# One transformer layer on 8 cores: weight loads issued by ScalarE in place of SyncE

## The chip, the cores and the metric

The kernel runs on the 8 cores of one Trainium2 chip. Every core works on its own two sequences and no core talks to another. The metric is the device time of the slowest core, in microseconds (us).

The engines of a core are TensorE (PE in the rows; PEld its weight loads), VectorE (DVE), ScalarE (ACT), GpSimd (POOL) and SyncE (SP). SP computes nothing: here it waits on semaphores and issues transfers (DMAs). An engine name with a q behind it (SPq, ACTq) is that engine's instruction queue: its waits and its DMA issues.

## The reference

For each of 16 sequences of 2048 tokens with 1024 channels:

```python
xn = layernorm(x)
K, Q, V = split(xn @ W_kqv.T)               # 16 heads of 64
Q, K = rope(Q), rope(K)
attn = softmax(causal(Q @ K.T / 8)) @ V
xr = mu_r * xn + (1 - mu_r) * shift(xn)      # shift: the token before
xk = mu_k * xn + (1 - mu_k) * shift(xn)
ffn = sigmoid(xr @ W_r.T) * (square(relu(xk @ W_k.T)) @ W_v.T)
y = x + attn @ W_o.T + ffn
```

## The kernel before

A core works through 8 blocks (NBLK) of 512 tokens: four blocks (J = 0 to 3) of its first sequence, then four of its second. A block of a larger J attends to more keys (512 to 2048), so blocks 0 and 4 have the shortest softmax rows and blocks 3 and 7 the longest.

Each block has the same parts. First the projections: K and Q (16 output tiles n of 8 matmuls each, L444), then V (16 tiles m, L456), which ACT evacuates to `vtok` (L777). VectorE applies the rotary maps, and GpSimd adds the rotated halves by accumulating DMAs (L310). SP then copies K to `ktil` (`k_moves`, 2 DMAs, L246) and Q to `qdup` (`q_moves`, 4 DMAs, L253). PE can begin the attention only when both have landed and V is evacuated.

Then comes `stage(b)`, the attention in 64 steps, one unit of 128 queries of one head per step. PE computes scores (L468 to L474) into a short ring of PSUM banks, DVE takes the row maximum (L655; L660 and L665 for J = 3), ACT takes the exponential into a slot of `pbuf` (`soft`, L737; L741 and L743 for J = 3), SP transposes that slot into `pt` by a DMA (L266), and PE multiplies it with V a few steps later (L515). `pbuf` has 6, 6, 4 or 3 slots (NP), so `soft` waits until the transposition of an older unit has landed. The 24 output tiles of the feed-forward part (L492) are spread over the same steps; 16 of them are evacuated by ACT (`ffn_epi`: tanh L751, relu L753). SP also transposes the softmax's reciprocals (`rr`, L274). After the stage PE computes the output projection (L429).

The weights don't fit on chip. GpSimd first casts them once to bf16 in HBM (`wtmp`, 28 groups of 512 KB, `cast(g)`, one semaphore `d_cast[g]` each). Every block then loads all 28 groups into 5 slots `wbuf` (NSLOT), in the order K and Q (0 to 7), V (8 to 11), feed-forward (12 to 23), output (24 to 27). `load(i)` waits for the cast (block 0 only), for the matmuls that read the slot before, and for the slot's earlier load, and then issues one DMA (L231). All loads stand in SP's program, among its other DMAs: loads 1 to 11, `k_moves`, loads 12 to 15, `q_moves`, load 16, and loads 17 to 28 inside the stage at 12 of its steps (28 is the next block's 0).

Every engine runs its program in the order in which it is written; semaphores alone order the engines among each other.

Of the kernel before, what the change touches and what calls it, by code (L numbers as in the profile page):

```python
# [22 lines left out]
NBLK = BSEQ * NJ  # L23
NSLOT = 5
NGRP = 28
# [53 lines left out]
def nsteps(b):  # L79
    return pv_start(b, nsets(b) - 1) + DUR[b % NJ] + 1  # L80
# [7 lines left out]
def f_end(n):  # L88
    return f_start(n) + 1
# [15 lines left out]
def build_program():  # L105
# [101 lines left out]
    def w_val(i):  # L207

        return 16 * (i // NSLOT + 1)
# [3 lines left out]


    def sync(e):
        def load(i):
            b, g = i // NGRP, i % NGRP
            if b == 0:
                e.wait_ge(d_cast[g], 16)
            if i >= NSLOT:  # L220
                pb, pg = (i - NSLOT) // NGRP, (i - NSLOT) % NGRP
                if pg < 8:
                    e.wait_ge(p_kq, 16 * pb + 2 * pg + 2)
                elif pg < 12:
                    e.wait_ge(p_v, 16 * pb + 4 * (pg - 8) + 4)
                elif pg < 24:
                    e.wait_ge(p_f, 24 * pb + 2 * (pg - 12) + 2)
                else:
                    e.wait_ge(p_wo, 8 * pb + 2 * (pg - 24) + 2)
                e.wait_ge(d_w[i % NSLOT], w_val(i - NSLOT))  # L230
            e.dma_start(out=wbuf[i % NSLOT][:], in_=wtmp_h[WORDER[g]]).then_inc(d_w[i % NSLOT], 16)  # L231

        def maps(b):
            if b > 0:
                e.wait_ge(v_kq, 16 * b)
# [20 lines left out]
        def stage(b):  # L256
            J = b % NJ
            for st in range(nsteps(b)):
# [9 lines left out]
                for s in range(nsets(b)):  # L268
                    if rec_step(b, s) + 1 == st:
                        S = sets_before(b) + s  # L270
                        e.wait_ge(g_rb, S + 1)
                        if S >= 2:
                            e.wait_ge(v_ev, S - 1)
                        e.dma_start_transpose(out=rr[S % 2][:][:, 0:64 * UN[J]].rearrange("p (t q) -> p t q", q=128),  # L274
                                              in_=rb[S % 2][:][:, 0:64 * UN[J]]).then_inc(d_r[S % 2], 16)
                for g in range(17, 29):
                    if f_end(2 * (g - 17) + 1) + 1 == st and NGRP * b + g < NGRP * NBLK:
                        load(NGRP * b + g)
                if st == 4 and b + 1 < NBLK:
                    maps(b + 1)  # L280

        maps(0)
        load(0)
        for b in range(NBLK):
            for g in range(1, 12):
                load(NGRP * b + g)
            k_moves(b)
            for g in range(12, 16):
                load(NGRP * b + g)
            q_moves(b)  # L290
            load(NGRP * b + 16)
            stage(b)
        e.wait_ge(d_y, 16 * NBLK)

# [427 lines left out]


    def scalar(e):
        def soft(b, u):
            J = b % NJ
            t = unit(b, u)[1]
# [18 lines left out]
        def ffn_epi(b, n):  # L746
            e.wait_ge(p_f, 24 * b + n + 1)
            if n < 8:
                if n >= 2:
                    e.wait_ge(g_f, 16 * b + n - 1)  # L750
                e.activation(tmp[n % 2][:], bank(f_bank(b, n)), AF.Tanh, scale=0.5).then_inc(a_f, 1)  # L751
            else:
                e.activation(f13[:, n - 8, :], bank(f_bank(b, n)), AF.Relu).then_inc(a_f, 1)  # L753
# [7 lines left out]
        def stage(b):  # L761
            for st in range(nsteps(b)):
                if st < 64:
                    soft(b, st)
                for n in range(16):
                    if f_end(n) == st + 1:
                        ffn_epi(b, n)
                if b + 1 < NBLK and st == min(SQSTEP[b % NJ] + 1, nsteps(b) - 1):
                    ln_rstd(b + 1)

        e.wait_ge(v_init, 1)
        ln_rstd(0)
        for b in range(NBLK):
            for m in range(16):
                g, tt = m // 4, m % 4
                e.wait_ge(p_v, 16 * b + m + 1)
                e.activation(vt3[:, 4 * (b % NJ) + tt, 256 * g:256 * g + 256], bank(m % 4)[:, 0:256], AF.Copy  # L777
                             ).then_inc(a_v, 1)
            stage(b)

    with es:
# [74 lines left out]
```

## Time and profile before

| what | value |
|---|---|
| time, median of 3 runs | 2192.51 us (2191.89 to 2197.25) |
| profiled execution: span of its slowest core, 7 | 2170.0 us |
| spans of the 8 cores in it | 2138.7 to 2170.0 us |
| time outside the span (median less span) | 22.5 us |
| busy share PE, DVE, ACT, POOL | 70%, 54%, 38%, 17% |
| DMA queue of SP; of GpSimd (share of 16 DMA engines) | 66.3%; 18.8% |

The span runs from a core's first instruction to its last. No engine is busy throughout; the share of an engine is a mean over blocks whose limits differ, so the stages have to be read one by one. Line numbers (L231) are those of the kernel before.

### The profile page before, as it was taken

Reading aid. Unit: us, or ns where it says so; the run is one execution under the profiler, and the core shown is the slowest. Engines: PE = TensorE matmul, PEld = TensorE weight load, DVE = VectorE, ACT = ScalarE, POOL = GpSimd, SP = SyncE. Lnnn points to the kernel's source line nnn. Section 1 sums busy time; section 2 is a strip of 40 time slices with the busy share of each in tenths; the row PEclk is TensorE's granted clock in tenths of the full one; section 3 lists DMA queues with packets and bytes.
Section 4 is the critical chain, followed back from the end, with each engine's and each line's share of the span. In section 5 each row is a group of like instructions: output and inputs, shape, how many; then the busy total and the mean of one; then the engine's idle time right before and its main releaser. Section 6 shows DMA issues by size and latency. Waiting matters only on the chain.

```text
span 2170.0 us, 29481 instructions; the slowest of 8 cores (2138.7 to 2170.0 us)
## 1 busy us (share of the span) xinstructions
PE 1521.2 (70%) x8960; PEld 654.6 (30%) x8960; DVE 1175.8 (54%) x1632; ACT 815.1 (38%) x1568; POOL 374.2 (17%) x485
## 2 busy tenths in 40 slices
PE   4628695879577595676566968598868768666755
PEld 1302242224233251222233323322333323322222
DVE  4403572577366673566645346356646766456653
ACT  0114303650465303656411530354126640356542
POOL 3303320222110220010202231122111121001000
PEclk8858897989899795778678988778878979678776
DMA  9989968997999888788849466899689996779784
GB/s 142 198 161 180 161 186 183 171 173 199 196 179 187 140 217 159 152 167 149 151 125 229 109 138 176 181 175 169 176 196 182 194 164 179 172 148 162 145 150 102
DMA packets 716280, 364.81 MB, mean 168 GB/s; under 512 B 616784, under 2 KB 678240, under 8 KB 715104
## 3 DMA queue, kind: packets, MB, share of 16 engines
q1 hardware_dynamic: 669056, 297.89, 66.3%
q0 software_dynamic: 47072, 65.03, 18.8%
q8 instruction: 78, 1.28, 0.3%
q14 instruction: 74, 0.61, 0.1%
HBM read 184.56 MB, written 31.46 MB: 100 GB/s over the span
## 4 chain that ended last, share of the span: by engine, by line
PE 30%; DMA 25%; SPq 16%; issue 11%; DVE 9%; ACT 6%; POOL 1%; another core or an unknown queue 0%; DVEq 0%; ACTq 0%; POOLq 0%
SPq L266 11%; DMA pt<-pbuf 10%; PE ps L492 8%; DMA qdup<-pt 6%; PE ps L429 5%; PE ps L444 5%; PE ps L515 5%; DMA pt<-pt 4%; PE ps L468 3%; SPq L274 3%; DVE nm L655 2%; PE ps L473 2%; ACT pbuf L737 2%; DMA wtmp<-wrt 2%; DVE pt L616 2%
## 5 line engine op out<-in xcount | busy, mean ns | idle before, releaser
L655 DVE TENSOR_REDUCE nm<-ps 128x1 f32<-128x128 f32 (+11 forms) x384 | 390.0, 1021 | 487.1 <-PE ps L474 486.1
L737 ACT ACTIVATE pbuf<-ps,nm 128x128 bf16<-128x128 f32 (+11 forms) x384 | 365.3, 953 | 432.9 <-DVE nm L655 340.7
L492 PE MATMUL ps<-f,wbuf 128*128 128x512 bf16 x1536 | 482.2, 432 | 35.6 <-POOL f L339 14.7
L468 PE MATMUL ps<-ktil,qdup 64*128 64x512 bf16 (+3 forms) x1152 | 272.0, 401 | 332.7 <-DMA qdup<-pt 118.0
L515 PE MATMUL ps<-pt,vtok 128*64 128x256 bf16 (+2 forms) x2048 | 202.6, 340 | 145.6 <-DMA pt<-pbuf 123.9
L468 PEld LDWEIGHTS ps<-ktil,qdup 64*128 64x128 bf16 x1152 | 65.5, 95 | 612.7 <-issue 609.9
L444 PE MATMUL ps<-xn,wbuf 128*128 128x512 bf16 x1024 | 229.1, 384 | 21.3 <-DVE xn L597 12.2
L741 ACT ACTIVATE pbuf<-ps,nm 128x1024 bf16<-128x1024 f32 x128 | 142.6, 1114 | 235.0 <-DVE ps L665 234.1
L777 ACT ACTIVATE vtok<-ps 128x256 bf16<-128x256 f32 x128 | 49.2, 384 | 471.3 <-PE ps L456 471.3
L665 DVE TENSOR_SCALAR_CACHE_REDUCE ps<-ps,nm 128x640 f32<-128x640 f32 (+3 forms) x128 | 139.8, 1092 | 153.1 <-PE ps L474 151.3
L660 DVE TENSOR_REDUCE nm<-ps 128x1 f32<-128x1024 f32 x128 | 156.1, 1220 | 60.5 <-PE ps L468 59.8
L515 PEld LDWEIGHTS ps<-pt,vtok 128*64 128x64 bf16 x2048 | 124.2, 130 | 187.9 <-issue 175.6
L492 PEld LDWEIGHTS ps<-f,wbuf 128*128 128x128 bf16 x1536 | 118.3, 102 | 198.9 <-issue 113.3
L472 PE MATMUL ps<-ktil,qdup 64*128 64x128 bf16 x512 | 122.8, 240 | 63.7 <-DMA qdup<-pt 61.5
L347 POOL CAST rb<-rec 128x256 bf16<-128x256 f32 (+1 forms) x96 | 54.7, 569 | 592.4 <-DVE rec L680 592.3
L444 PEld LDWEIGHTS ps<-xn,wbuf 128*128 128x128 bf16 x1024 | 100.4, 98 | 148.6 <-issue 28.6
L474 PE MATMUL ps<-mtile,i 64*64 64x128 bf16 x512 | 132.6, 259 | 0.0
L473 PE MATMUL ps<-mtile,i 64*64 64x128 bf16 x512 | 132.4, 259 | 0.0
L310 POOL DMA_DIRECT2D pt<-pt x128 | 100.9, 1199 | 178.6 <-DVE pt L614 105.1
L429 PE MATMUL ps<-attn,wbuf 128*128 128x512 bf16 x512 | 121.4, 400 | 7.4 <-DVE attn L689 7.4
L456 PE MATMUL ps<-wbuf,xn 128*128 128x256 bf16 x1024 | 116.9, 277 | 13.6 <-DMA wbuf<-wtmp 13.1
L743 ACT ACTIVATE pbuf<-ps,nm 128x640 bf16<-128x640 f32 (+3 forms) x128 | 121.0, 946 | 0.0
(62 smaller groups left out, 1402.3 us busy)
## 6 DMA issues: line engine op xcount, KB each, us to landing
wbuf<-wtmp SPq DMA_DIRECT2D x224, 512.0 KB, 5.6
pt<-pt POOLq DMA_DIRECT2D x128, 128.0 KB, 7.3
qdup<-pt SPq DMA_DIRECT2D x32, 512.0 KB, 13.0
y<-f POOLq DMA_DIRECT2D x8, 2048.0 KB, 8.0
xn<-x POOLq DMA_DIRECT2D x8, 1024.0 KB, 12.4
ktil<-pt SPq DMA_DIRECT2D x16, 512.0 KB, 10.9
pt<-pbuf SPq DMA_TRANSPOSE x512, 4.0
f<-x POOLq DMA_DIRECT2D x16, 512.0 KB, 10.7
```

Of the source, the lines that this page charges most:

```text
L266: e.dma_start_transpose(out=pt_set(b, s)[:, j, 0:kext // 128, 128 * tl:128 * tl + 128], in_=p_slot(b, st)[:, 0:kext]).then_inc(d_p[(64 * b ...
L429: mm = e.matmul(bank(fco % 4), wb3[i % NSLOT][:, dc, 128 * fc2:128 * fc2 + 128], attn3[:, dc, :], start=(dc == 0), stop=(dc == CH - 1))
L444: mm = e.matmul(bank(n % 4), wb3[i % NSLOT][:, ci, 128 * fc2:128 * fc2 + 128], xn3[:, ci, 1:513], start=(ci == 0), stop=(ci == CH - 1))
L468: mm = e.matmul(ps[:, co:co + N - D], qs, kt4[r:r + 64, h, chn // 2, 0:N - D], start=True, stop=True)
L473: e.matmul(ps[0:64, c:c + 128], i64[r:r + 64, :], mtile[r:r + 64, 64:192], start=False, stop=True)
L492: mm = e.matmul(bank(f_bank(b, n)), wb3[i % NSLOT][:, ci, 128 * fc2:128 * fc2 + 128], rhs[:, ci, :], start=(ci == 0), stop=(ci == CH - 1))
L515: mm = e.matmul(ps[64 * j:64 * j + 64, 512 * 6 + qs:512 * 6 + qh], vt3[:, kti, 64 * (h0 + j):64 * (h0 + j) + 64], pt_set(b, s)[:, j, kti, ...
L655: e.tensor_reduce(out=nm[:, u:u + 1], in_=ps[:, co:co + kext], axis=AX.X, op=OP.max, negate=True).then_inc(v_max, 1)
L660: e.tensor_reduce(out=nm0[:, u:u + 1], in_=ps[:, c0:c0 + 1024], axis=AX.X, op=OP.max, negate=True).then_inc(v_max, 1)
L665: e.tensor_scalar(out=ps[:, c1:c1 + k1], in0=ps[:, c1:c1 + k1], scalar1=-1.0, scalar2=nm0[:, u:u + 1], op0=OP.mult, op1=OP.min, accum_out= ...
L737: e.activation(P[:, 0:kext], ps[:, co:co + kext], AF.Exp, bias=nm[:, u:u + 1], scale=1.0, accum_out=l0[:, u:u + 1]).then_inc(a_exp, 1)
L741: e.activation(P[:, 0:1024], ps[:, c0:c0 + 1024], AF.Exp, bias=nm[:, u:u + 1], scale=1.0, accum_out=l0[:, u:u + 1]).then_inc(a_exp, 1)
```

## The change

`load` moves from SP's program to ACT's, with the same waits and the same DMA. In block 0 ACT issues loads 0 to 4 ahead of its first layer-norm work (`ln_rstd(0)`), and loads 5 to 12 ahead of the first V evacuation. In the later blocks loads 1 to 12 stand behind the stage before. Loads 13 to 16 stand one behind each group of four V evacuations. In the stage the 12 loads stand at the same steps as before, behind that step's `soft` and `ffn_epi`.

```diff
     def sync(e):
-        def load(i):
...
-            e.dma_start(out=wbuf[i % NSLOT][:], in_=wtmp_h[WORDER[g]]).then_inc(d_w[i % NSLOT], 16)
-
...
-                for g in range(17, 29):
-                    if f_end(2 * (g - 17) + 1) + 1 == st and NGRP * b + g < NGRP * NBLK:
-                        load(NGRP * b + g)
...
         maps(0)
-        load(0)
         for b in range(NBLK):
-            for g in range(1, 12):
-                load(NGRP * b + g)
             k_moves(b)
-            for g in range(12, 16):
-                load(NGRP * b + g)
             q_moves(b)
-            load(NGRP * b + 16)
             stage(b)
...
     def scalar(e):
+        def load(i):
...
+            e.dma_start(out=wbuf[i % NSLOT][:], in_=wtmp_h[WORDER[g]]).then_inc(d_w[i % NSLOT], 16)
+
...
                 for n in range(16):
                     if f_end(n) == st + 1:
                         ffn_epi(b, n)
+                for g in range(17, 29):
+                    if f_end(2 * (g - 17) + 1) + 1 == st and NGRP * b + g < NGRP * NBLK:
+                        load(NGRP * b + g)
...
         e.wait_ge(v_init, 1)
+        load(0)
+        for g in range(1, NSLOT):
+            load(g)
         ln_rstd(0)
         for b in range(NBLK):
+            for g in range(NSLOT if b == 0 else 1, 13):
+                load(NGRP * b + g)
             for m in range(16):
...
                              ).then_inc(a_v, 1)
+                if tt == 3:
+                    load(NGRP * b + 13 + g)
             stage(b)
```

In the order of instructions, first SP at the beginning of the stage of block 4 (J = 0), before:

```order
L266 DMA_TRANSPOSE pt<-pbuf 128x1x128 [waits a_exp] x2
L266 DMA_TRANSPOSE pt<-pbuf 128x2x128 [waits a_exp] x2
L266 DMA_TRANSPOSE pt<-pbuf 128x3x128 [waits a_exp]
L238 DMA mapblk<-ropemaps 128x2x512 [waits v_kq,d_map]
L266 DMA_TRANSPOSE pt<-pbuf 128x3x128 [waits a_exp]
L231 DMA wbuf<-wtmp 128x2048 [waits p_f,d_w4]
L266 DMA_TRANSPOSE pt<-pbuf 128x4x128 [waits a_exp] x2
L266 DMA_TRANSPOSE pt<-pbuf 128x1x128 [waits a_exp] x2
L231 DMA wbuf<-wtmp 128x2048 [waits p_f,d_w0]
```

And the same place of SP in the change, where a_exp is the semaphore of the exponentials:

```order
L249 DMA_TRANSPOSE pt<-pbuf 128x1x128 [waits a_exp] x2
L249 DMA_TRANSPOSE pt<-pbuf 128x2x128 [waits a_exp] x2
L249 DMA_TRANSPOSE pt<-pbuf 128x3x128 [waits a_exp]
L221 DMA mapblk<-ropemaps 128x2x512 [waits v_kq,d_map]
L249 DMA_TRANSPOSE pt<-pbuf 128x3x128 [waits a_exp]
L249 DMA_TRANSPOSE pt<-pbuf 128x4x128 [waits a_exp] x2
L249 DMA_TRANSPOSE pt<-pbuf 128x1x128 [waits a_exp] x2
```

SP's queue in the stage is transpositions alone. ACT at that place of the change (p_f counts the feed-forward tiles that PE has finished, d_w0 and d_w4 the earlier loads of a slot, d_p the transpositions):

```order
L728 ACTIVATE pbuf,l<-ps,nm 128x384 [waits v_max] x2
L742 ACTIVATE tmp<-ps 128x512 [waits p_f,g_f]
L714 DMA wbuf<-wtmp 128x2048 [waits p_f,d_w4]
L728 ACTIVATE pbuf,l<-ps,nm 128x512 [waits d_p4,v_max]
L728 ACTIVATE pbuf,l<-ps,nm 128x512 [waits d_p5,v_max]
L742 ACTIVATE tmp<-ps 128x512 [waits p_f,g_f]
L728 ACTIVATE pbuf,l<-ps,nm 128x128 [waits d_p0,v_max]
L728 ACTIVATE pbuf,l<-ps,nm 128x128 [waits d_p1,v_max]
L714 DMA wbuf<-wtmp 128x2048 [waits p_f,d_w0]
```

The loads now stand between ACT's instructions, some behind a `ffn_epi` (the first one here) and some directly behind a `soft` (the second). The other place is block 0, SP before, from its load 11 on:

```order
L231 DMA wbuf<-wtmp 128x2048 [waits d_cast11,p_kq,d_w1]
L246 DMA ktil<-pt 64x8x512 [waits d_kr]
L246 DMA ktil<-pt 64x8x512
L231 DMA wbuf<-wtmp 128x2048 [waits d_cast12,p_kq,d_w2]
L231 DMA wbuf<-wtmp 128x2048 [waits d_cast13,p_v,d_w3]
L231 DMA wbuf<-wtmp 128x2048 [waits d_cast14,p_v,d_w4]
L231 DMA wbuf<-wtmp 128x2048 [waits d_cast15,p_v,d_w0]
L253 DMA qdup<-pt 64x8x512 [waits d_qr]
L253 DMA qdup<-pt 64x8x512 x3
L231 DMA wbuf<-wtmp 128x2048 [waits d_cast16,p_v,d_w1]
```

ACT in block 0 of the change, from load 11 to its first `soft`:

```order
L714 DMA wbuf<-wtmp 128x2048 [waits d_cast11,p_kq,d_w1]
L714 DMA wbuf<-wtmp 128x2048 [waits d_cast12,p_kq,d_w2]
L776 ACTIVATE vtok<-ps 128x256 [waits p_v] x4
L714 DMA wbuf<-wtmp 128x2048 [waits d_cast13,p_v,d_w3]
L776 ACTIVATE vtok<-ps 128x256 [waits p_v] x4
L714 DMA wbuf<-wtmp 128x2048 [waits d_cast14,p_v,d_w4]
L776 ACTIVATE vtok<-ps 128x256 [waits p_v] x4
L714 DMA wbuf<-wtmp 128x2048 [waits d_cast15,p_v,d_w0]
L776 ACTIVATE vtok<-ps 128x256 [waits p_v] x4
L714 DMA wbuf<-wtmp 128x2048 [waits d_cast16,p_v,d_w1]
L728 ACTIVATE pbuf,l<-ps,nm 128x128 [waits v_max] x2
```

The waits for the casts 12 to 16, which stood ahead of `q_moves` (and of load 16 behind it) on SP, stand among ACT's V evacuations and ahead of its first `soft`.

## Rows read from the trace of the kernel before

**Rows 1.** The page: its head, and section 4, the chain that ended last, by engine.

```profile
span 2170.0 us, 29481 instructions; the slowest of 8 cores (2138.7 to 2170.0 us)
...
PE 30%; DMA 25%; SPq 16%; issue 11%; DVE 9%; ACT 6%; POOL 1%; another core or an unknown queue 0%; DVEq 0%; ACTq 0%; POOLq 0%
```

**Rows 2.** Waits, whole span: engine, line, releaser: us in total, times, longest.

```profile
PE ps L515 <- DMA pt<-pbuf: 123.9, 51, 17.1
...
PE ps L468 <- ACT pbuf L737: 108.8, 100, 5.1
...
ACT pbuf L737 <- DMA pt<-pbuf: 89.7, 44, 7.3
```

**Rows 3.** Chain by line, windows 150:271, 358:492, 575:750, 1195:1307, 1618:1795.

```profile
by line: DMA pt<-pbuf 28.0%; SPq L266 22.6%; PE ps L492 22.2%; issue 5.5%; PE ps L473 3.2%; PE ps L468 3.0%; PE ps L515 2.2%; ACT pbuf L737 2.2%; SPq L231 2.1%; SPq L274 2.0%; PE ps L472 1.6%; ACT L757 1.1%; POOL f L339 0.9%; DVE nm L655 0.
...
by line: SPq L266 26.9%; PE ps L492 18.1%; issue 10.5%; DMA pt<-pbuf 8.5%; SPq L274 7.6%; ACT pbuf L737 5.5%; PE ps L515 5.0%; PE ps L468 3.9%; PE ps L473 3.7%; DVE nm L655 2.9%; PE ps L405 2.2%; SPq L231 1.8%; PE ps L472 0.8%; POOL f L339 
...
by line: DMA pt<-pbuf 18.0%; SPq L266 17.9%; issue 12.5%; DVE nm L655 9.6%; PE ps L492 7.1%; ACT pbuf L737 5.7%; PE ps L515 4.8%; SPq L274 4.5%; PE ps L468 4.2%; DMA rr<-rb 4.1%; SPq L231 2.2%; PE ps L412 1.8%; PE ps L473 1.3%; DVE f L703 0
...
by line: SPq L266 55.4%; DMA pt<-pbuf 10.4%; issue 7.6%; SPq L274 6.3%; PE ps L492 6.3%; SPq L231 4.3%; PE ps L412 3.0%; PE ps L515 1.1%; SPq L238 1.0%; SPq L263 0.8%; PE ps L468 0.7%; PE ps L473 0.6%; DVE f L590 0.6%; ACT pbuf L737 0.6%; S
...
by line: SPq L266 18.5%; DMA pt<-pbuf 16.3%; issue 14.7%; DVE nm L655 10.1%; PE ps L492 8.5%; ACT pbuf L737 6.3%; DMA rr<-rb 5.6%; PE ps L468 4.4%; PE ps L515 3.8%; SPq L274 2.6%; PE ps L412 2.0%; SPq L231 1.7%; PE ps L473 1.4%; DVE f L703 
```

**Rows 4.** Timeline of SP, stage of block 4: start us, us, instructions.

```profile
1207.59 1.20 SPq L266 DMA_TRANSPOSE pt<-pbuf  x1
1208.95 0.45 SPq L231 DMA_DIRECT2D wbuf<-wtmp  x1
1209.50 4.96 SPq L266 DMA_TRANSPOSE pt<-pbuf  x4
```

**Rows 5.** Waits of SP and ACT, window 1195.4:1306.6, then of SP, 842.3:1110.3.

```profile
SPq L263 <- ACT pbuf L737: 5.5, 4, 3.7
...
ACT pbuf L737 <- DMA pt<-pbuf: 30.3, 17, 6.8
...
SPq L263 <- ACT pbuf L743: 91.8, 42, 8.4
```

**Rows 6.** Page, section 6: DMA issues of the weights, KB, us to landing.

```profile
wbuf<-wtmp SPq DMA_DIRECT2D x224, 512.0 KB, 5.6
```

**Rows 7.** Line L231, stage of block 3: issue ns min/median/max.

```profile
L231 SPq DMA_DIRECT2D wbuf<-wtmp x12: 456/950/1100, 865.1 to 1063.8; - x12
```

**Rows 8.** Timeline of ACT, stage of block 3 (two places).

```profile
870.47 0.60 ACT L751 ACTIVATE tmp<-ps 128x512 f32<-128x512 f32 x1 [0.28 <-PE ps L492]
...
901.54 1.11 ACT L741 ACTIVATE pbuf<-ps,nm 128x1024 bf16<-128x1024 f32 x1 [1.08 <-DVE ps L665]
```

**Rows 9.** Line L732 (ACT's wait for a `pbuf` slot), window 901.5:902.

```profile
L732 ACTq EVENT_SEMAPHORE  x1: 17/17/17, 901.6 to 901.6; - x1
```

**Rows 10.** Chain, window 0:165, in order of time.

```profile
128.24 20.50 DMA qdup<-pt
```

**Rows 11.** Timeline of SP, block 0: loads 4 and 16, and `q_moves`.

```profile
44.33 0.32 SPq L231 DMA_DIRECT2D wbuf<-wtmp  x1
...
125.64 9.24 SPq L253 DMA_DIRECT2D qdup<-pt  x4
135.08 3.49 SPq L231 DMA_DIRECT2D wbuf<-wtmp  x1
```

**Rows 12.** Timeline of ACT, block 0: first layer-norm work, first exponential.

```profile
28.58 1.28 ACT L757 ACT_TABLE_LOAD   x1 [28.58 <-DVE f L590]
...
150.20 0.37 ACT L737 ACTIVATE pbuf<-ps,nm 128x128 bf16<-128x128 f32 x1 [41.12 <-DVE nm L655]
```

**Rows 13.** Busy time by stretch; the last three numbers are PEclk, DMA share, GB/s.

```profile
150.00:160.00 10.00, 10.00 (x37) 2.95 (x36) 2.11 (x6) 4.47 (x12) 0.62 (x2) 0.56 0.15 29
160.00:180.00 20.00, 15.10 (x85) 5.50 (x83) 5.95 (x13) 8.18 (x25) 6.06 (x9) 0.90 1.10 155
...
1372.00:1394.00 22.00, 1.21 (x6) 0.36 (x6) 0.27 (x1) 0.02 (x1) 0.95 (x1) 0.55 0.98 202
```

**Rows 14.** Timeline of SP ahead of block 5's stage.

```profile
1373.58 6.49 SPq L253 DMA_DIRECT2D qdup<-pt  x4
1380.22 2.13 SPq L231 DMA_DIRECT2D wbuf<-wtmp  x1
```

More of the change, by code:

```diff
@@ L215, in sync @@
     def sync(e):
-        def load(i):
[L217 to L230, printed above, removed]
-            e.dma_start(out=wbuf[i % NSLOT][:], in_=wtmp_h[WORDER[g]]).then_inc(d_w[i % NSLOT], 16)
         def maps(b):
@@ L724, in scalar @@
     def scalar(e):
+        def load(i):
+            b, g = i // NGRP, i % NGRP
+            if b == 0:
+                e.wait_ge(d_cast[g], 16)
+            if i >= NSLOT:
+                pb, pg = (i - NSLOT) // NGRP, (i - NSLOT) % NGRP
+                if pg < 8:
+                    e.wait_ge(p_kq, 16 * pb + 2 * pg + 2)
+                elif pg < 12:
+                    e.wait_ge(p_v, 16 * pb + 4 * (pg - 8) + 4)
+                elif pg < 24:
+                    e.wait_ge(p_f, 24 * pb + 2 * (pg - 12) + 2)
+                else:
+                    e.wait_ge(p_wo, 8 * pb + 2 * (pg - 24) + 2)
+                e.wait_ge(d_w[i % NSLOT], w_val(i - NSLOT))
+            e.dma_start(out=wbuf[i % NSLOT][:], in_=wtmp_h[WORDER[g]]).then_inc(d_w[i % NSLOT], 16)
         def soft(b, u):
```

## The prediction, made before the changed kernel was run

> **What bounds the kernel now.** I read the page first, then the chain that ended last stage by stage, then the waits of the engines on that chain, and last the timelines at the places that the change touches. The chain [rows 1] has no single owner: PE has 30% of the 2170.0 us, transfers 25%, and SP's queue, which only issues, 16%. So the question is where SP is late.
>
> The chain by stage answers it [rows 3]. In the stage of block 4 (J = 0) 55.4% of the time lies on SP issuing transpositions (L266), and 4.3% on SP issuing weight loads (L231). In that stage SP waited for an exponential for only 5.5 us of 111, and ACT waited 30.3 us for transpositions to land and free a slot [rows 5]: SP is the pace-maker. In block 3 (J = 3) it is the other way round: SP waited 91.8 us for exponentials [rows 5]. There the loop of PE's scores, DVE's maximum and ACT's exponential sets the pace. The other stages lie between. Over the whole span PE waits 123.9 us and ACT 89.7 us for transposed data, and PE 108.8 us for ACT's exponential [rows 2].
>
> **The change part by part.** There are 224 loads of 512 KB [rows 6]: 95 in stages (12 in each, 11 in the last) and 129 around them. The bytes stay; only who issues them changes.
>
> *SP's time in the stages.* Around a load, the transposition ends at 1207.59 + 1.20 = 1208.79, the load takes 0.45, and the next transposition starts at 1209.50 [rows 4]. That is 0.71 us between two transpositions. Without a load it is 0.09 (four in 4.96 us, by 1.17 each, have three gaps of 0.09). So a load that goes gives SP 0.62 us. On the chain L231 has 2.1% of 121 us, 1.8% of 134, 2.2% of 175, 4.3% of 112 and 1.7% of 177 [rows 3]: 2.5 + 2.4 + 3.9 + 4.8 + 3.0 = 16.6 us. In the other three stages it isn't among the lines listed, and I count nothing. With the gaps beside it that is 16.6 x 0.62 / 0.45 = 23 us. Other paths stand close behind (in block 1 PE's L492 has 18.1%), so I take four fifths, **-18 us**. The ends are 0 (the next path is already there) and -23.
>
> *ACT's time in the stages.* No row shows ACT issuing a DMA. What it costs depends on whether ACT's queue issues while ACT computes. It does run ahead: the wait for the next unit's slot passed at 901.6, while the exponential that began at 901.54 still had a microsecond to run [rows 8, 9]. So a load directly behind a `soft` should go out under that exponential and cost nothing; if the cover fails, it costs the issue. At 5 of the 12 steps of a stage the load stands behind a `ffn_epi` in place of a `soft`. A tanh runs for 0.60 us [rows 8], and two semaphore waits and the issue take about as long (0.55 by 0.45 and two gaps of some 0.05), after which the next exponential, queued behind the load, can start. I take 0.2 us exposed for each. That matters in the six stages with J of 1 or more, where PE waits for ACT: 30 x 0.2 = **+6 us**. In blocks 0 and 4 ACT waits for SP anyway. The ends: 0, and all 71 loads of the six stages exposed, which is a rival below. The wait for p_f costs nothing: PE finishes those tiles before it computes the scores that the same step's `soft` has already waited for.
>
> *Ahead of the stages of blocks 1 to 7.* PE sits idle until `q_moves` has landed. Before, load 16 was issued behind it (1380.22 against 1373.58) [rows 14]. Now it goes when V is evacuated, ahead of `q_moves` and on another queue, while the DMA engines are full: share 0.98 at 202 GB/s [rows 13]. 512 KB at that rate are 2.6 us. Part of load 16 runs beside the moves already, so I take 1 us per block, **+7 us**; the ends are 0 and +18 (7 x 2.6). It could also be a gain, since `q_moves` no longer stands in line behind loads 12 to 15; that is a rival too. ACT's V evacuations wait a little for the issues among them, but behind V PE does only 1.21 us of work in 22 us [rows 13], waiting for `q_moves`, which covers it.
>
> *The start, block 0.* PE's attention begins at 149.2, when `q_moves` lands (128.24 + 20.50 = 148.7) [rows 10]. SP issued it at 125.64 only because load 15 ahead of it waited for its cast [rows 11]. That wait is gone from SP. But it reappears on ACT. ACT's first layer-norm work, at 28.58 before [rows 12], now stands behind load 4, so it starts at about 44.6 [rows 11]. Most of these 16 us come back, because the projections then find their weights loaded; I estimate K and Q 5 us late, the casts behind them too. The last four V evacuations stand behind cast 15 (125.6 + 5, then some 3 us: 134), and the first `soft` behind cast 16, which had landed by 135.08 before [rows 11]: at the latest 140, against 150.20 before [rows 12]. So the stage should begin 10 to 16 us earlier. What that saves is less, since the next block's input and two casts, which were read in that hole, now fall into the stage, and the DMA engines are full there (1.10 from 160 to 180). The stretch that was idle is 150 to 160, with a share of 0.15 [rows 13]: 10 x 0.85 = **-9 us**. The ends are -16 and +5 (if the casts come later still).
>
> The sum is -18 + 6 + 7 - 9 = **-14 us**: a span of 2156 us. The 22.5 us between the span of the profiled execution and the median of the runs stay, so the time is **2178 us** against 2192.51 (-0.65%). About 0.3%, 6.6 us, is what a measurement of this kernel can tell from no change.
>
> **The rivals.**
>
> *ACT pays for each issue (slower).* The place is the six stages with J of 1 or more, where PE waits for ACT's exponential. If the issue isn't hidden under a running instruction, each of the 71 loads costs 0.45 to 0.95 us, SP's own median there [rows 4, 7], say 0.65: 46 us in place of 6, which gives 2178 + 40 = 2218. If an issue also has to wait until SP's transposition has been issued (1.20 us, half of it on average at a share of two thirds: 0.4), it is 75 us and 2247. It decides the sign from 0.28 us a load, where 71 x 0.28 = 20 eats up the other three terms. For it speaks that ACT's program is one queue; against it the wait that passed ahead of time [rows 9]. The Trainium skill, Perfetto Trace Analysis, section DMA Instruction - HWDGE (DVE, Sync), says that the block that generates descriptors is locked for exclusive use by one sequencer; by that rule ACT would stand behind SP's transpositions as in the second case. No row here shows two queues issuing at once.
>
> *The weights leave the line of the transpositions (faster still).* All of SP's transfers stand in one queue. If what is issued behind a load also lands behind it, a queue of their own for the loads helps more than the issue time. 95 of 512 transpositions follow a load directly. If half of their share (19%) of the 213.6 us of waits for transposed data [rows 2] goes, that is 20 us, and if `q_moves` gains 2 us a block in place of losing 1, another 21: 2137. Against it stands that the DMA engines are often full, and a second queue adds no bandwidth. The Trainium skill, DMA: Bandwidth & Descriptors, section Queues, rings and completion order, states that each DMA engine takes turns between the queues that have work; by that rule the transpositions would no longer wait for a whole load.
>
> *Nothing that can be measured.* Where the DMA engines are full (1.10 early in block 0's stage), SP's freed time turns into later landing, and the start keeps only what block 0's stage gives back: -3 to -5 us, 2188.
>
> **How the numbers follow.** The forecast has a chance of 0.50, with a range of its own of 2164 to 2188; ACT pays 0.23; faster still 0.12; nothing 0.15. The predicted time is the forecast's. The range of 2150 to 2212 holds the forecast, nothing, and the near halves of the other two. Faster by over 0.3% (below 2185.9): nearly all of the forecast and the second rival, 0.60. Within: most of the third, and the rest of the forecast, 0.17. Slower: the first rival, 0.23.
>
> **What would show it.** In the stage of block 4 SP's gap between transpositions should be 0.09 everywhere, the stage about 5 us shorter, and ACT's wait for transposed data below 30.3 us. In blocks 1 and 3 the idle time of ACT behind a load should not grow, and PE's wait for L737 should stay near 108.8 us. The first exponential should come at 135 to 142. `q_moves` should land about 1 us later after its issue. The forecast is wrong if ACT's issues take longer than 0.5 us, if SP's transpositions become slower in issuing while loads are in flight, or if block 0 ends no earlier.

## The result: slower by 2%, and the profile after

The changed kernel took 2241.27 us (median of 4 runs, 2226.89 to 2284.7) against 2192.2 us for the kernel before in the same job (4 runs, 2186.46 to 2197.25). The ratio is 1.0203, with an interval of 1.0165 to 1.0241; it leaves out a run in which the cores of one die were held back. The prediction was 2178 us, faster.

The page of the profiled execution of the change: its head, the chain by engine, and the loads' line of section 6 (KB, us to landing).

```profile
span 2240.0 us, 29481 instructions; the slowest of 8 cores (2195.2 to 2240.0 us)
...
PE 32%; DMA 29%; issue 11%; SPq 10%; DVE 9%; ACT 5%; POOL 2%; ACTq 0%; DVEq 0%; POOLq 0%
...
wbuf<-wtmp ACTq DMA_DIRECT2D x224, 512.0 KB, 5.6
```

SP's part of the chain falls from 16% to 10% [rows 1], as it was meant to, and the transfers' part rises from 25% to 29%. The loads land as fast as before by their median [rows 6]. The waits, in the columns of [rows 2]:

```profile
PE ps L489 <- DMA pt<-pbuf: 168.8, 55, 26.2
...
PE ps L442 <- ACT pbuf L728: 115.0, 98, 7.3
...
DVE attn L663 <- DMA rr<-rb: 101.0, 50, 9.2
...
ACT pbuf L728 <- DMA pt<-pbuf: 76.2, 41, 4.5
ACT vtok L776 <- DMA wtmp<-wrt: 75.7, 2, 68.8
```

PE's wait for transposed data grew from 123.9 to 168.8 us, with a longest of 26.2 against 17.1. ACT's exponential (L728, before L737) keeps PE waiting 115.0 us against 108.8, and ACT's own wait for a slot fell from 89.7 to 76.2. VectorE's wait for the reciprocals, which SP transposes too, nearly doubled; of before:

```profile
DVE attn L689 <- DMA rr<-rb: 57.4, 42, 8.1
```

So the loss isn't on ACT but in the transfers behind SP. What an issue costs ACT, line L714 (ns min/median/max):

```profile
L714 ACTq DMA_DIRECT2D wbuf<-wtmp x224: 325/326/365, 19.8 to 2149.4; - x112
```

Where it was lost shows when each block is cut in two: its stage (first transposition to the first matmul of the output projection) and the part ahead of it (from there to the next block's first transposition). These are means over the 8 cores of one execution each, worked out from the starts in the records. The rows of the other kernels, told of below, are differences to before.

| kernel | first transposition | stages of blocks 0 to 7 | sum of stages | ahead of blocks 1 to 7, sum |
|---|---|---|---|---|
| before, us | 150.6 | 120.2, 138.0, 184.8, 273.5, 115.3, 136.0, 182.9, 261.5 | 1412.2 | 572.2 |
| the change | -10.6 | +15.2, +1.9, +4.0, **+31.2**, -6.4, +4.1, +6.3, +9.5 | +65.8 | +3.1 |
| e1_stage_on_sp | -10.9 | +9.5, +2.7, +0.2, +1.3, +0.3, -0.7, +1.0, +2.4 | +16.6 | +0.4 |
| e2_stage_on_act | +3.2 | +4.9, +2.1, +3.7, +25.2, -5.6, +3.6, +5.3, +8.4 | +47.8 | +2.1 |
| e3_tiny_on_act | +4.0 | +1.9, +0.6, +1.1, +2.4, +1.3, +2.9, +1.5, +4.1 | +15.9 | +0.9 |
| e4_load28_late | -9.6 | +12.7, +3.2, +9.9, +9.5, -6.8, +4.0, +10.4, +8.3 | +51.2 | +1.4 |
| e5_tail, up to its tail | +3.6 | +2.3, +1.5, +0.6, +0.4, +1.7, -0.4, -0.3, +1.7 | +7.5 | +1.1 |
| e9_only28 | -10.3 | +9.7, -0.7, -0.4, +22.6, +0.4, +0.5, -2.0, +2.4 | +32.5 | +0.4 |
| e7_change_acc_late | -11.0 | +8.6, +0.7, +5.3, +9.6, -10.0, +2.0, +5.0, +0.9 | +22.1 | +9.6 |
| e6_acc_late | -10.8 | +7.5, +0.8, -3.5, +1.9, -3.4, -1.4, -3.0, -4.0 | -5.2 | +11.1 |
| e10_best | -10.4 | +5.4, -2.6, -4.2, +1.9, -7.6, -0.7, -3.6, -6.5 | -17.8 | +10.4 |

A stage that two kernels have alike differs by up to 3 us or so between executions, and the whole by more: e5_tail is the kernel before up to its tail, and reads 12 us longer in all. The one execution of before in the table was a short one. Its longest span is 22.5 us under the median time, where the change's profiled execution took 2241.57 us with a span of 2240.0. So those 22.5 us, which the prediction carried over, are mostly a difference between executions, and differences to before read some 12 us too large. Block 4's stage is shorter in the change, as predicted. The start is earlier, but block 0's stage is longer. About half of the loss is in block 3. PE's waits in its stage, of the change (core 1) and of before (core 7):

```profile
PE ps L489 <- DMA pt<-pbuf: 62.4, 12, 26.2
PE ps L442 <- ACT pbuf L732: 54.6, 39, 7.4
```

```profile
PE ps L468 <- ACT pbuf L741: 51.6, 39, 6.7
PE ps L515 <- DMA pt<-pbuf: 30.6, 11, 17.1
```

ACT isn't the cause here either (54.6 against 51.6); transposed data cost 31.8 us more. Near the end of that stage GpSimd adds the residual: two accumulating DMAs of 512 KB, `f<-x`, issued behind the last feed-forward tile (step 54 or so). The transpositions from 1050 us on, the accumulates beside them, and the stretch of the accumulates on the page's scale (span, busy time of PE, PEld, DVE, ACT, POOL, then PEclk, DMA share, GB/s), of the change on core 1:

```profile
L249 SPq DMA_TRANSPOSE pt<-pbuf x12: 1502/2146/25937, 1048.7 to 1118.9; - x12
...
DMA to landing us min/median/max: 3.8/5.3/33.0
...
L329 POOL DMA_DIRECT2D f<-x x2: 847/984/1121, 1089.2 to 1089.9; - x2
...
DMA to landing us min/median/max: 28.3/30.0/31.7
...
1089.20:1121.00 31.80, 4.90 (x14) 1.41 (x14) 3.93 (x7) 3.96 (x8) 2.17 (x4) 0.50 1.27 70
```

The same of before on core 7:

```profile
L266 SPq DMA_TRANSPOSE pt<-pbuf x17: 1317/1862/10052, 1028.2 to 1108.3; - x17
...
DMA to landing us min/median/max: 3.8/4.3/13.6
...
L355 POOL DMA_DIRECT2D f<-x x2: 848/984/1119, 1062.5 to 1063.2; - x2
...
DMA to landing us min/median/max: 10.0/11.9/13.9
...
1062.50:1076.50 14.00, 9.19 (x60) 4.24 (x60) 8.92 (x12) 6.05 (x12) 2.19 (x4) 0.72 1.01 160
```

One transposition took 33.0 us to land, and both accumulates some 30 us in place of 12. All that time the DMA engines read as full (1.27) and moved 70 GB/s, where they moved 160 before. PE stood still beside them: 4.90 us of work in 31.8, at a granted clock of 0.50, the lower of its two levels. I call this a jam. In the change it stands in block 3 on six of the eight cores (29.5 to 35.4 us for the transposition of step 55); on cores 0 and 2 that step's neighbour took 13.9 and 13.7, as before.

### The profile page after: what moved, and what is told of

Read it like the earlier page. It is cut to its first block, busy times and chain, and to the rows that moved or that the text cites. A ratio compares the mean times of both kernels' runs of the same rounds, so it can differ in the third digit from the quotient of the medians.

```text
span 2240.0 us, 29481 instructions; the slowest of 8 cores (2195.2 to 2240.0 us)
## 1 busy us (share of the span) xinstructions
PE 1539.3 (69%) x8960; PEld 661.6 (30%) x8960; DVE 1176.0 (52%) x1632; ACT 817.4 (36%) x1568; POOL 375.1 (17%) x485
## 3 DMA queue, kind: packets, MB, share of 16 engines
q0 software_dynamic: 47072, 65.03, 18.3%
## 4 chain that ended last, share of the span: by engine, by line
PE 32%; DMA 29%; issue 11%; SPq 10%; DVE 9%; ACT 5%; POOL 2%; ACTq 0%; DVEq 0%; POOLq 0%
DMA pt<-pbuf 14%; PE ps L466 9%; SPq L249 7%; PE ps L418 6%; PE ps L489 5%; PE ps L403 5%; DMA qdup<-pt 5%; DMA pt<-pt 4%; PE ps L442 3%; DMA rr<-rb 2%; DVE nm L629 2%; PE ps L447 2%; SPq L257 2%; DMA wtmp<-wkqvt 2%; DMA wtmp<-wrt 2%
## 5 line engine op out<-in xcount | busy, mean ns | idle before, releaser
L728 ACT ACTIVATE pbuf<-ps,nm 128x128 bf16<-128x128 f32 (+11 forms) x384 | 366.1, 955 | 419.9 <-DVE nm L629 328.1
L466 PE MATMUL ps<-f,wbuf 128*128 128x512 bf16 x1536 | 487.9, 436 | 42.6 <-POOL f L313 17.1
L489 PE MATMUL ps<-pt,vtok 128*64 128x256 bf16 (+2 forms) x2048 | 207.1, 346 | 192.3 <-DMA pt<-pbuf 168.8
L418 PE MATMUL ps<-xn,wbuf 128*128 128x512 bf16 x1024 | 226.8, 382 | 30.5 <-DVE xn L571 30.5
L732 ACT ACTIVATE pbuf<-ps,nm 128x1024 bf16<-128x1024 f32 x128 | 142.8, 1116 | 274.7 <-DVE ps L639 268.4
L418 PEld LDWEIGHTS ps<-xn,wbuf 128*128 128x128 bf16 x1024 | 100.3, 98 | 155.6 <-issue 33.7
L430 PE MATMUL ps<-wbuf,xn 128*128 128x256 bf16 x1024 | 120.8, 282 | 32.9 <-ACT vtok L776 22.6
## 6 DMA issues: line engine op xcount, KB each, us to landing
xn<-x POOLq DMA_DIRECT2D x8, 1024.0 KB, 13.6
ktil<-pt SPq DMA_DIRECT2D x16, 512.0 KB, 13.6
f<-x POOLq DMA_DIRECT2D x16, 512.0 KB, 10.6
```

Of the source, the lines that this page charges most:

```text
L418: mm = e.matmul(bank(n % 4), wb3[i % NSLOT][:, ci, 128 * fc2:128 * fc2 + 128], xn3[:, ci, 1:513], start=(ci == 0), stop=(ci == CH - 1))
L466: mm = e.matmul(bank(f_bank(b, n)), wb3[i % NSLOT][:, ci, 128 * fc2:128 * fc2 + 128], rhs[:, ci, :], start=(ci == 0), stop=(ci == CH - 1))
L489: mm = e.matmul(ps[64 * j:64 * j + 64, 512 * 6 + qs:512 * 6 + qh], vt3[:, kti, 64 * (h0 + j):64 * (h0 + j) + 64], pt_set(b, s)[:, j, kti, ...
L728: e.activation(P[:, 0:kext], ps[:, co:co + kext], AF.Exp, bias=nm[:, u:u + 1], scale=1.0, accum_out=l0[:, u:u + 1]).then_inc(a_exp, 1)
L732: e.activation(P[:, 0:1024], ps[:, c0:c0 + 1024], AF.Exp, bias=nm[:, u:u + 1], scale=1.0, accum_out=l0[:, u:u + 1]).then_inc(a_exp, 1)
```

## The experiments

**Theory.** A transposition in flight gets late when another queue's transfer uses the DMA engines with it. In one queue a load only delays what stands behind it. **Rivals:** ACT pays for issuing (it explains the time as well); or only bytes count, and the queue makes no difference.

**1. The loads of the stages back on SP** (12 in each stage; the others stay on ACT).

```diff
     def sync(e):
...
+                for g in range(17, 29):
+                    if f_end(2 * (g - 17) + 1) + 1 == st and NGRP * b + g < NGRP * NBLK:
+                        load(NGRP * b + g)
...
     def scalar(e):
...
-                for g in range(17, 29):
-                    if f_end(2 * (g - 17) + 1) + 1 == st and NGRP * b + g < NGRP * NBLK:
-                        load(NGRP * b + g)
```

Expected: 

> The change with the 12 loads of each stage back on SP; the loads of the start and between the stages stay on ACT. Theory S (a transposition in flight beside a transfer of another queue lands late, and that is what the stages lose): the stages of blocks 1 to 7 are as before, block 0 begins about 10 us earlier and gives some of it back, ratio to before 0.99 to 1.00 (2175 to 2195 us). Theory I (ACT pays for each issue in the stages): the same here, so this run only says whether the loss lies in the stages. Theory F (the loss lies in block 0 and between the stages, where ACT now waits for casts): 2225 us or more remain.

Measured: 2179.87 us, ratio to before 0.996 (0.9936 to 0.9984), faster than both kernels. The stages lose 16.6 us in place of 65.8, 9.5 of it in block 0. So nearly the whole loss came with the stages' loads, and moving the other 129 gains a little. PE waits for ACT's exponentials (all lines, mean of the cores) 227.0 us here, where ACT issues no load in a stage, and 228.4 in the change; its waits for transposed data are 119.9 and 152.0.

**2. Only the loads of the stages on ACT**, the reverse; against the kernel before:

```diff
     def sync(e):
...
-                for g in range(17, 29):
-                    if f_end(2 * (g - 17) + 1) + 1 == st and NGRP * b + g < NGRP * NBLK:
-                        load(NGRP * b + g)
...
     def scalar(e):
...
+                for g in range(17, 29):
+                    if f_end(2 * (g - 17) + 1) + 1 == st and NGRP * b + g < NGRP * NBLK:
+                        load(NGRP * b + g)
```

Expected: 

> Only the 12 loads of each stage go to ACT; all others stay on SP as before. Theories S and I: all of the loss or more, ratio 1.02 to 1.03 (2236 to 2258 us), with block 3's stage 30 us or more longer and block 4's some 5 us shorter. Theory F: no loss, 2180 to 2195 us.

Measured: 2242.83 us, 1.0228 (1.0171 to 1.0286), the change's whole loss. Block 3 has +25.2 (30 or more was expected), with the jam on four cores.

**3. ACT issues something small**: the kernel before, with a DMA of 4 KB by ACT at the same 12 steps of each stage. The added DMA's data is used by nothing.

```diff
+        def tiny(b, g):
...
+            e.wait_ge(p_f, 24 * b + 2 * (g - 17) + 2)
...
+            e.dma_start(out=tinybuf[:], in_=wtmp_h[WORDER[g % NGRP]][:, 0:16]).then_inc(d_tiny, 16)
```

Expected: 

> The kernel before, with all weight loads on SP, and in addition ACT issues at the same 12 steps of each stage a tiny DMA (4 KB: 128 rows of 32 bytes) with the same wait on the feed-forward tiles; nothing uses it. Theory I: the issue costs ACT the same whatever its size, so the stages of blocks 1, 2, 3, 5, 6 and 7 lose as much as in the change, 2225 us or more. Theory S: next to nothing travels on the second queue, so the time is that of before within 0.3% (2186 to 2199 us).

Measured: 2197.28 us, 1.0033 (1.0003 to 1.0063): 7 us for ACT's 95 waits and issues, each issue as long as that of a load (0.33 us). The rival "ACT pays" is at most 14 us by this interval, and far too small.

**4. Load 28 behind the stage.** In the change load 28 is issued shortly before the accumulates.

```diff
     def scalar(e):
...
-                for g in range(17, 29):
+                for g in range(17, 28):
...
-            for g in range(NSLOT if b == 0 else 1, 13):
+            for g in range(NSLOT if b == 0 else 0, 13):
```

Expected: 

> The change, except that load 28 (the next block's first) is issued by ACT behind the stage in place of step 55, where GpSimd's two accumulating loads of x run at the same time. Theory S: in block 3 the two transpositions that landed after 26 to 30 us land within 15, its stage is some 20 us shorter, and the time falls by 10 to 25 us against the change (2216 to 2231 us). If these two transpositions are slow because of x's loads alone, on the transpositions' now shorter line, nothing changes: 2235 to 2245 us.

Measured: 2224.93 us, 1.0155 (1.0092 to 1.0218). Block 3 falls from +31.2 to +9.5, but blocks 2 and 6 rise by 5.9 and 4.1: there the transposition of step 56 now took 17.0 to 22.4 us, on three and seven cores (core 0, block 2: share 1.15 at 81 GB/s beside the accumulates). The jam moved; it isn't a matter of load 28 as such.

**5. The disputed cost by itself.** To the kernel before comes a tail of phases behind the last store of y, in which nothing else is at work. Phase C of it, eight transpositions and four loads in SP's queue:

```diff
+        for k in range(8):
+            e.dma_start_transpose(**tra(k)).then_inc(t_t, 16)
+            if k % 2:
+                e.dma_start(**ldw(k // 2)).then_inc(t_l, 16)
```

Expected: 

> The kernel before, with a tail behind the last store of y that changes no output: eight transpositions of 128 x 2048 on SyncE's queue (A) alone, (C) with four 512 KB weight loads behind them in the same queue, (D) beside the same four loads on ScalarE's queue, (E) beside two of GpSimd's accumulates f<-x; then (B) the four loads alone, (F) the two accumulates alone, (H) four copies of 256 KB inside SBUF (the q moves) alone and (G) beside four loads on ScalarE's queue. Theory 'a transposition suffers from another queue': C takes about A + B, while D takes longer than A + B by at least a quarter and single transpositions in it land two to three times as late as those of A; E takes longer than A + F in the same way; G, which has plain copies only, takes no more than H + B. Theory 'bytes': the order or the queue makes no difference, C and D agree within a tenth and neither D nor E is over A + B or A + F. Theory 'issue' (ScalarE's start of a load is what costs): D's loads start late, the transpositions land as in A.

The phases A (L308), C (L314), D (L320, ACT's loads L839) and E (L324, accumulates L444) on core 0, with the times to landing of each line, and the stretch of E's accumulates (columns as above):

```profile
L308 SPq DMA_TRANSPOSE pt<-pbuf x8: 1317/2364/3596, 2170.9 to 2188.0; - x8
DMA to landing us min/median/max: 4.3/4.7/5.6
...
L314 SPq DMA_TRANSPOSE pt<-pbuf x8: 1809/2266/4013, 2201.6 to 2224.5; - x8
DMA to landing us min/median/max: 4.4/4.6/6.0
...
L320 SPq DMA_TRANSPOSE pt<-pbuf x8: 1324/2328/11211, 2230.9 to 2255.7; - x8
DMA to landing us min/median/max: 4.5/4.6/13.3
L839 ACTq DMA_DIRECT2D wbuf<-wtmp x4: 364/454/1257, 2230.9 to 2232.2; - x4
DMA to landing us min/median/max: 4.1/8.3/10.8
L324 SPq DMA_TRANSPOSE pt<-pbuf x8: 1371/2444/13102, 2260.7 to 2288.4; - x8
DMA to landing us min/median/max: 4.4/5.1/16.6
...
2260.80:2276.40 15.60, 0.00 (x0) 0.00 (x0) 0.00 (x0) 0.00 (x0) 1.75 (x2) 0.50 0.98 106
```

Phase E on core 7:

```profile
L324 SPq DMA_TRANSPOSE pt<-pbuf x8: 1566/2448/23079, 2266.5 to 2304.4; - x8
DMA to landing us min/median/max: 4.6/5.2/26.5
L444 POOL DMA_DIRECT2D f<-x x2: 855/1027/1199, 2266.6 to 2267.2; - x2
DMA to landing us min/median/max: 22.3/24.0/25.7
...
2266.60:2292.30 25.70, 0.00 (x0) 0.00 (x0) 0.00 (x0) 0.00 (x0) 1.75 (x2) 0.50 1.11 66
```

From start to start the phases take, on core 0, 21.8 (A), 9.0 (B), 29.2 (C), 29.8 (D), 32.8 (E) and 11.1 us (F). On no core is D longer than A + B (27.5 to 30.4 against 30.0 to 31.8): with loads no throughput is lost, my expectation failed, and "bytes" is right for these totals. What differs is who is late: in one queue no transposition lands after more than 6.8 us on any core, beside ACT's four loads the first two take 10.3 to 13.9. Beside the accumulates throughput is lost on most cores. A + F is 32.8 to 33.7; E takes 30.5 and 32.8 on cores 6 and 0, but 36.6 to 43.4 on the other six, where the first two transpositions land after 19.9 to 26.5 us. This is the jam with nothing else at work, milder than in block 3, and with the accumulates 0.15 us behind the first transposition on every core. G (18.3 to 19.1) is below H + B on every core: plain copies show no loss either, though they too land late (up to 16.7 us, alone 9.0).

**6. The accumulates out of the way.** Kernel 1, with `f<-x` behind the landing of the block's last transposition.

```diff
     def gpsimd(e):
...
                     if b + 1 < NBLK:
                         x_sq(b + 1)
-                    e.wait_ge(v_f, 8 * (b + 1))
-                    for half in range(2):
...
+            last = 64 * b + 63
+            e.wait_ge(v_f, 8 * (b + 1))
+            e.wait_ge(d_p[last % 6], p_val(last))
+            for half in range(2):
```

Expected: 

> The version with the loads of the stages back on SyncE (2179.9 us), and GpSimd's two accumulates f<-x of each block put behind the landing of the block's last transposition instead of behind the feed-forward. Theory 'a transposition suffers from another queue': the transpositions of steps 54 to 58 land in 3 to 6 us in every block where they took 10 to 14, each stage is 2 to 6 us shorter; the sum of VectorE behind the output product waits some 5 to 10 us for the accumulates, so that each boundary is longer by about as much: 2170 to 2200 in all, and the two parts show apart. Theory 'bytes': the 1 MB that the accumulates move is only moved out of the stage; the transpositions of steps 54 to 58 gain less than 3 us each, stages stay within 1 us, and the time is 2190 to 2220.

Waits of PE and VectorE in it:

```profile
PE ps L511 <- DMA pt<-pbuf: 107.5, 51, 17.1
...
DVE f L601 <- DMA f<-x: 53.6, 8, 8.6
```

Measured: 2168.93 us, 0.9897 (0.9861 to 0.9933), the first version clearly faster than before. No transposition from step 50 on takes more than 7.1 us (10 to 19 in kernel 1), the stages are 21.8 us shorter than in kernel 1, and VectorE's wait for the accumulates gives half back ahead of the stages (+10.7 in all, where 5 to 10 at each boundary was expected). The trade pays.

**7. The same in the change.** The edit of kernel 6 (here its core), made to the changed kernel:

```diff
+            e.wait_ge(d_p[last % 6], p_val(last))
```

Expected: 

> The whole change with the two accumulates f<-x of each block put behind the landing of the block's last transposition. Theory 'a transposition suffers from another queue, and in block 3 from two at once': block 3's stage, 31 us longer than before in the change, is 5 to 15 us longer (what the loads alone cost, as in block 3's steps 3 to 20); the stages of blocks 2 and 6 keep their 4 to 6 us; the boundaries take 5 to 10 us each, so 2215 to 2275 in all. Rival 'it is load 28 by itself': the stage of block 3 stays 20 to 30 us longer, since load 28 is where it was.

Measured: 2210.48 us, 1.0102 (1.0054 to 1.0150). Block 3 is at +9.6: the jam is gone with load 28 where the change has it. The time is below the 2215 expected, as the boundaries cost less here too. Against kernel 6 the stages are still 27.3 us longer (22.1 against -5.2), block 4 being 6.6 shorter: this is what the second queue costs without the jam, ACT's issues included.

**8. Offsets.** The tail again: three transpositions (SP) with two accumulates, or one load by ACT, begun ever later; then with the load in SP's own queue.

```diff
     def gpsimd(e):
...
+            for d in range(j):
+                n += 1
+                e.memset(tmp[1][:, 0:256], 0.0).then_inc(t_g, 1)
+                e.wait_ge(t_g, n)
+            for half in range(2):
...
     def scalar(e):
...
+            for d in range(j):
...
+            e.dma_start(out=wbuf[0][:], in_=wtmp_h[0]).then_inc(t_a, 16)
```

Expected: 

> The kernel before, with a tail behind the last store of y that changes no output. First nine rounds of three transpositions of 128 x 2048 on SyncE's queue, with GpSimd's two accumulates f<-x started ever later (0 to 8 short memsets of GpSimd ahead of them); then nine rounds of three transpositions with one 512 KB load on ScalarE's queue, started ever later in the same way; then four rounds in which that load stands in SyncE's own queue, first, second, third and last. Theory 'mixing': where the accumulates begin while a transposition's own packets move, that transposition and the accumulates hold each other up, to over 20 us each at the worst offset (29 to 35 us in block 3 of the change), where they take 12 at the others; beside a single load on ScalarE's queue the transpositions in flight land 2 to 5 us later than the 4.3 alone, and the load in 5 to 8 us; in SyncE's own queue the transpositions ahead of the load land as without it, and the ones behind it about 2 us later. Theory 'bytes': every round takes the same time to within 2 us, wherever the accumulates or the load begin, and nothing lands after more than 16 us.

The rounds with three, five and six memsets on core 1 (columns as above):

```profile
2212.40:2230.50 18.10, 0.00 (x0) 0.00 (x0) 0.00 (x0) 0.00 (x0) 2.69 (x5) 0.50 0.93 145
2260.00:2293.00 33.00, 0.00 (x0) 0.00 (x0) 0.00 (x0) 0.00 (x0) 3.31 (x7) 0.50 1.13 79
2293.00:2311.20 18.20, 0.00 (x0) 0.00 (x0) 0.00 (x0) 0.00 (x0) 3.62 (x8) 0.50 0.96 145
```

and the transpositions (L297) and accumulates (L440) of the second of them:

```profile
L297 SPq DMA_TRANSPOSE pt<-pbuf x3: 1892/2229/26630, 2260.0 to 2264.2; - x3
DMA to landing us min/median/max: 4.5/28.7/29.2
L440 POOL DMA_DIRECT2D f<-x x2: 862/1040/1217, 2262.7 to 2263.2; - x2
DMA to landing us min/median/max: 19.9/23.9/27.9
```

Here the jam is again, and harder: the same bytes take 33 us in place of 18, at 79 GB/s with the engines just as full. It stands at four and five memsets, on the four odd cores (29.3 to 33.4 us; the even ones 18.0 to 23.5); at all other offsets every core takes 17.0 to 19.7. With a load the total is 10.2 to 12.1 us in all rounds, in either queue. But beside ACT's load the slower of the first two transpositions lands in 5.4 to 8.2 us in every round; in SP's own queue those ahead of the load take 4.2 to 4.9 and the one behind it 5.3 to 6.0 (2 us more was expected, it is about 1). "Bytes" is refuted for the accumulates and holds for the load.

**9. Only load 28 on ACT**, the other eleven on SP; against kernel 1:

```diff
     def sync(e):
...
-                for g in range(17, 29):
+                for g in range(17, 28):
...
     def scalar(e):
...
+                for g in range(28, 29):
+                    if f_end(2 * (g - 17) + 1) + 1 == st and NGRP * b + g < NGRP * NBLK:
+                        load(NGRP * b + g)
```

Expected: 

> The version with the loads of the stages back on SyncE (2179.9 us), but load 28 of each block, the one that comes just ahead of the accumulates f<-x, issued by ScalarE. Theory 'mixing': in block 3 this load makes the transposition of step 54 and the one of the reciprocals late by 2 to 3 us, so that the transposition of step 55 moves at the same time as the accumulates; it lands after 25 to 35 us on most of the cores, and block 3's stage is 10 to 25 us longer than in that version, the other stages within 3 us: 2190 to 2205 in all. Rival 'each load on the second queue costs the same': 1 of 12 loads costs a twelfth of 48 us, 4 us, and no block stands out: 2184.

Measured: 2206.77 us, 1.0078 (1.0055 to 1.0100): 27 us more than kernel 1, where a twelfth of the loss would be 4. Block 3's stage is 21.3 us longer than in kernel 1, the others within 3.4. The row of the transpositions at its end on core 5, as above:

```profile
L266 SPq DMA_TRANSPOSE pt<-pbuf x10: 1484/2252/24795, 1049.4 to 1116.2; - x10
...
DMA to landing us min/median/max: 4.0/5.5/32.1
```

Here and in the change this load makes the transposition of step 54 land 1.0 to 2.9 us behind the start of the accumulates, where in kernel 1 it landed between 0.1 us ahead and 0.8 behind, and before 0.2 to 0.3 ahead; the transposition of step 55, issued 0.7 us ahead of them, then moves together with them. In the change the cores on which step 54 landed 1.0 and 1.2 us behind it didn't jam, those from 1.5 to 2.9 did; in kernel 9 two of 1.2 didn't, and the six from 1.2 to 2.3 did (21.5 to 39.7 us). So this load is what brings the jam here, and by itself costs little. That it does so by shifting a transposition into the accumulates fits these landings but isn't shown: in kernel 2 a core with 1.6 didn't jam, and kernel 5 jammed on some cores and not on others at one offset.

**10. Both gains together**: kernel 6, with the stage's loads on ACT in block 4 alone; against kernel 6:

```diff
     def sync(e):
...
-                    if f_end(2 * (g - 17) + 1) + 1 == st and NGRP * b + g < NGRP * NBLK:
+                    if f_end(2 * (g - 17) + 1) + 1 == st and b != 4 and NGRP * b + g < NGRP * NBLK:
...
     def scalar(e):
...
+                for g in range(17, 29):
+                    if f_end(2 * (g - 17) + 1) + 1 == st and b == 4 and NGRP * b + g < NGRP * NBLK:
+                        load(NGRP * b + g)
```

Expected: 

> The version with the accumulates f<-x behind the last transposition (2168.9 us), and in block 4 alone, where a query tile sees only its own 512 keys and SyncE never waits, the loads of the stage issued by ScalarE. The relief of SyncE's queue that was predicted for this stage is real if block 4's stage is 4 to 8 us shorter than in that version: 2161 to 2166. If the relief was only borrowed from another stage, block 4's stage gains as much and the boundary behind it gives it back: 2169.

Measured: 2163.06 us, 0.9894 (0.9861 to 0.9926): faster than both kernels, and not to be told from kernel 6. Block 4's stage is 4.2 us shorter than there, at the low end of the 4 to 8 expected; stages that weren't touched differ by up to 3.4, so this run alone doesn't show it.

## Why the prediction was wrong, by its own steps

**SP's time in the stages (-18).** The mechanism is there. In block 4 of the change SP's line is transpositions back to back:

```profile
1260.26 8.05 SPq L249 DMA_TRANSPOSE pt<-pbuf  x6
1268.47 1.19 SPq L257 DMA_TRANSPOSE rr<-rb  x1
1269.74 6.90 SPq L249 DMA_TRANSPOSE pt<-pbuf  x5
```

with 0.08 between the last two, where [rows 4] had 0.71 around a load. SP waits for exponentials in that stage 16.0 us against 5.5, and ACT for transposed data 25.2 against 30.3 [rows 5]. The stage is 6.4 us shorter (about 5 was forecast), 6.6 in kernel 7 against 6. In the other stages the relief isn't visible, so the size of -18 isn't shown: what the next step missed covers it.

**The step that failed: "The bytes stay; only who issues them changes."** It carried no term for what a transfer of another queue does to a transposition. In stage time such a term is +21 us for the jam in block 3 (kernel 9 against 1), and +27 for the rest, net of SP's relief and with ACT's issues in it (kernel 7 against 6); together 48, and the change's stages are 49 longer than kernel 1's (65.8 - 16.6). How the 27 divides between late transpositions, ACT and SP's relief wasn't measured apart. These are means of the cores in single executions; the median times, which go by the slowest core, are 27, 42 and 61 us apart. The profile of before held a hint: beside the accumulates, which already had a queue of their own, a transposition took 10 to 15 us in nearly every block of every core (13.6 in the rows above).

The rival that did name the queues had the sign wrong. It let the transpositions gain from no longer standing behind a load; but a load behind one in the same queue costs it nothing, and one ahead 1 us (kernel 8). On another queue it takes its share from the transposition that is being waited for. The Trainium skill, DMA: Bandwidth & Descriptors, section Queues, rings and completion order, has each DMA engine take turns between the queues; the landing times of kernel 8 agree (5.4 to 8.2 us beside a load of ACT, 4.2 to 4.9 ahead of one of SP). The Trainium skill, DMA: Bandwidth & Descriptors, section Rules for kernel authors, says that spreading DMAs over the issuing engines doesn't help bandwidth and only saves the sequencer's issue time. Kernel 8's totals with a load agree (10.2 to 12.1 us in either queue); for the kernel's time the measurement decides against it, since the second queue also delays what is waited for (kernel 2: 1.0228).

**ACT's time (+6).** Right in size as far as the runs tell: 0.33 us an issue, 7 us for all of it in kernel 3 (0.7 to 13.8 by its interval), and PE's wait for ACT's exponential 115.0 us against the 108.8 that it was to stay near. The rival "ACT pays", 2218 to 2247, holds the measured time and not its cause. Its second case, by which ACT stands behind SP's transpositions, isn't seen in the change: 587 of the 1792 issues on the eight cores began while SP was issuing a transposition, and none of ACT's issues took over 0.39 us.

**Ahead of the stages (+7).** +3.1, inside its bounds of 0 and 18, and not to be told from noise (+1.1 in kernel 5).

**The start (-9).** The first exponential came at 141.15 (135 to 142 was forecast):

```profile
141.15 0.37 ACT L728 ACTIVATE pbuf<-ps,nm 128x128 bf16<-128x128 f32 x1 [1.33 <-DVE nm L629]
```

But block 0's stage gives part of it back. First transposition and block 0's stage together read +5.9 in kernels 3 and 5, whose start is that of before, -1.5 in kernel 1 and +4.6 in the change. So kernel 1 keeps some 7 us, near the 9 forecast, and the change about 1: there its loads, GpSimd's casts and the transpositions use three queues in block 0. Transpositions that take over 9 us while no accumulate is in flight count 30 in block 0 before (all cores; 36 in kernel 5), 76 in kernel 1 and 169 in the change; in blocks 1 to 7 none, none and 30.

What would have shown it was named: "if SP's transpositions become slower in issuing while loads are in flight". SP's longest issue on the profiled core is 25.9 us, in the jam, against 10.1 before. It got neither a price nor a chance.

## What to carry to other kernels

Before a transfer goes to another queue, ask what it now shares the DMA engines with, and which of the two is waited for: in one queue a load delayed nothing ahead of it here, on a second one it did. Read that off the landing times of the urgent transfer beside any transfer that already has another queue. Here the gain lay in the opposite direction: keep GpSimd's accumulates away from the transpositions and move only the loads outside the stages (kernel 6, 0.9897).

## What the runs showed of the hardware

- Transpositions and accumulating DMAs can jam: in the rows above a busy share of 1.11 to 1.27 at 66 to 79 GB/s, where 0.93 to 1.01 at 106 to 160 stood without it, and a transposition that lands after some 20 to 40 us. In kernel 8 it came with the accumulates 2.2 and 2.6 us behind the first transposition, and not at 1.8 or 3.3, on the odd cores only; in kernel 5, at 0.15 us, on cores 1 to 5 and 7. What happens inside the DMA engines, and what picks the cores, stays open.
- Loads beside transpositions conserve throughput in the tail, yet in block 3 of the change the stretch from 876.5 to 890 us had a share of 1.26 at 125 GB/s, and a transposition and a load of 14.2 and 13.0 us. What the tail lacks for that wasn't found.
- An issue of a 512 KB load takes ACT 0.33 us (four back to back beside transpositions up to 1.6, kernel 5), SP between transpositions 0.95 (median of block 3's stage) [rows 7].
